# First batch: x normalised into memory of its own, two of its tiles turned ahead of the energies, and the second ctx turned amid the first attention

**Trace summary.** The page is one execution under the profiler, slowest core; times in us unless marked ns, Lnnn a source line. Parts: engine busy times, 40 slices in busy tenths (PEclk is TensorE's granted clock), DMA queues, the critical chain, the costliest instruction groups (busy, mean ns, idle before and its releaser), DMA issues.

```text
span 1013.8 us, 15860 instructions
## 1 busy us (share of the span) xinstructions
PE 982.8 (97%) x5542; PEld 870.0 (86%) x5545; DVE 712.0 (70%) x1444; ACT 552.9 (55%) x1026; POOL 438.1 (43%) x410
## 2 busy tenths in 40 slices
PE   7899999999989999999999999999999999999994
PEld 4688788788878888899999999999998989889894
DVE  5776556366678777777777778777878777777651
ACT  5673343353223666566565666656665556655652
POOL 2202102002003656555666655666565665565432
PEclk9999999999999999999999999999999999999998
DMA  8300210101126588667777777777876788778743
GB/s 300 123 1 23 86 38 22 63 1 50 45 75 201 144 189 189 163 170 177 195 169 170 175 183 178 183 187 172 175 186 168 202 170 198 173 196 175 208 99 47
DMA packets 81697, 143.75 MB, mean 142 GB/s; under 512 B 7720, under 2 KB 42792, under 8 KB 81616
## 3 DMA queue, kind: packets, MB, share of 16 engines
q0 software_dynamic: 23264, 53.90, 29.3%
q1 hardware_dynamic: 57776, 87.77, 27.4%
q10 hardware_dynamic: 576, 1.05, 0.3%
HBM read 107.94 MB, written 34.75 MB: 141 GB/s over the span
## 4 chain that ended last, share of the span: by engine, by line
PE 82%; DVE 9%; ACT 4%; issue 3%; DMA 1%; DVEq 0%; POOLq 0%; POOL 0%; SPq 0%; ACTq 0%
PE bank L1640 22%; PE bank L1641 22%; PE bank L1642 22%; PE bank L1958 4%; PE bank L1905 4%; PE bank L1660 2%; PE bank L1817 1%; PE bank L1983 1%; PE bank L1984 1%; DVE e_full L1099 1%; ACT e_full L717 1%; PE bank L1739 1%; DMA prob<-in_L_ffn_wg_router 1%; DVE x_sb L1174 1%; ACT ehT L994 1%
## 5 line engine op out<-in xcount | busy, mean ns | idle before, releaser
L615 POOL DMA_INDIRECT out<-ys,add_idx x115 | 271.9, 2364 | 193.2 <-ACT ys L961 167.9
L1640 PE MATMUL bank<-eT,e_full 128*128 128x384 f32 (+11 forms) x512 | 177.9, 348 | 0.0
L1641 PE MATMUL bank<-eT,e_full 128*128 128x384 f32 (+11 forms) x512 | 175.4, 343 | 0.0
L1642 PE MATMUL bank<-eT,e_full 128*128 128x384 f32 (+11 forms) x512 | 175.4, 343 | 0.0
L597 POOL DMA_INDIRECT eg<-xn_rows,idx x96 | 105.1, 1095 | 48.4 <-POOL idx L592 21.5
L1640 PE MATMUL bank<-e_down,ehT 128*128 128x512 f32 (+1 forms) x288 | 113.5, 394 | 1.8 <-DVE ehT L1569 1.8
L1641 PE MATMUL bank<-e_down,ehT 128*128 128x512 f32 (+1 forms) x288 | 112.8, 392 | 0.0
L1642 PE MATMUL bank<-e_down,ehT 128*128 128x512 f32 (+1 forms) x288 | 112.4, 390 | 0.0
L1641 PEld LDWEIGHTS bank<-eT,e_full 128*128 128x128 f32 x512 | 96.4, 188 | 2.2
L1640 PEld LDWEIGHTS bank<-eT,e_full 128*128 128x128 f32 x512 | 96.2, 188 | 2.3
L1642 PEld LDWEIGHTS bank<-eT,e_full 128*128 128x128 f32 x512 | 96.2, 188 | 1.1
(11 more groups left out here) (240 smaller groups left out, 2255.4 us busy)
## 6 DMA issues: line engine op xcount, KB each, us to landing
raw<-in_L_ffn_w_gate SPq DMA_DIRECT2D x32, 704.0 KB, 6.1
raw<-in_L_ffn_w_up SPq DMA_DIRECT2D x32, 704.0 KB, 4.4
raw<-in_L_ffn_w_down SPq DMA_DIRECT2D x32, 512.0 KB, 4.6
raw<-in_L_ffn_w_down SPq DMA_DIRECT2D x32, 192.0 KB, 5.1
out<-x_sb SPq DMA_DIRECT2D x16, 256.0 KB, 2.0
xn_rows<-xn SPq DMA_DIRECT2D x14, 256.0 KB, 2.0
x_sb<-in_x SPq DMA_DIRECT2D x3, 1024.0 KB, 10.1
ctx_sb<-in_ctx SPq DMA_DIRECT2D x4, 512.0 KB, 5.1
```

Of the source, the lines that this page charges most:

```text
L615: pool.indirect_dma_start(out=out_rows, in_=ys[j][0:rows, :], in_offset=None, out_offset=bass.IndirectOffsetOnAxis(ap=add_of(q, j)[0:rows, ...
L1640: pe.matmul(ps, lhs[0], rhs[0], start=start, stop=False)
L1641: pe.matmul(ps, lhs[0], rhs[1], start=False, stop=False)
L1642: return pe.matmul(ps, lhs[1], rhs[0], start=False, stop=stop)
```

**Old kernel.**

- median of 3 runs: 1015.76 us (1015.43 to 1015.95)
- the profiled execution's own time: 1015.64 us
- its span in the profile: 1013.8 us
- mean granted TensorE clock: 0.994
- PE busy: 982.8 us (97%)
- DVE busy: 712.0 us (70%)
- ACT busy: 552.9 us (55%)
- POOL busy: 438.1 us (43%)
- chain that ended last, by engine: PE 82%, DVE 9%, ACT 4%, issue 3%, DMA 1%

**Task.**

```python
def attention(x, ctx, Wq, bq, Wk, bk):          # per batch: x [512, 512], ctx [512, 256]
    query, key = ctx @ Wq.T + bq, ctx @ Wk.T + bk            # [512, 128]
    prob = softmax(query @ key.T, axis=-1)                   # [n, m]
    return einsum("ln,mn->lm", layernorm(x), prob)

x = x + tanh(g_xattn) * attention(x, ctx, ...)   # 4 batches
x = x + tanh(g_ffn) * moe(layernorm(x))                      # 32 experts, top 6, and a shared expert
```

**Patch.** The first batch's normalised x gets memory of its own (`xl_first_sb`, over memory that the shared expert's hidden rows use later), so it needn't wait for the queries and keys. Its statistics are finished in two halves. Tiles 0 and 1 are normalised ahead of the query and key splits on ScalarE and turned ahead of the energies on TensorE. All four probability tiles of the first batch are scaled on VectorE, each behind its own sum, instead of two on each engine. Batch 1's ctx is turned between the second and the third attended product, and split there. The fillers are placed anew.

```diff
@@ -121,6 +121,7 @@
         h_home.close()
         more_home = ExitStack()
         xn_more = more_home.enter_context(nc.sbuf_tensor("xn_more", [P, 2, D], F32))
+        xl_first_sb = more_home.enter_context(nc.sbuf_tensor("xl_first_sb", [P, LT, D], F32))
         more_home.close()
         ehT = sb("ehT", [P, KF, 2 * MAIN], F32R)
         eh = [sb(f"eh{i}", [P, MAIN]) for i in range(KF)]
@@ -229,6 +230,7 @@
         idx_of = lambda q, j: S["idx"][q][:, j:j + 1]
         add_of = lambda q, j: S["add_idx"][q][:, j:j + 1]
         x_tile = lambda t: x_sb[:, t % RING, :]
+        xl_tile = lambda f, lt: A["xl"][:, lt, :] if f else xl_first_sb[:, lt, :]
         xn_tile = lambda f, lt: xn_more[:, lt - 2, :] if f == 0 and lt >= 2 else A["xn"][lt % 2][:]
 
 
@@ -575,12 +577,13 @@
                 pool.tensor_tensor(A["shift"][:, lo:lo + n], A["neg_mean"][:, lo:lo + n], A["rstd"][:, lo:lo + n],
                                    ALU.mult).then_inc(rstd_done, 1)
 
-            inv_std(0, 0, LT)
+            inv_std(0, 0, 2)
+            inv_std(1, 2, 2)
             for r in range(B):
                 for lt in range(LT):
-                    inv_std(r * (LT + 1) + 1 + lt, LT + lt, 1)
+                    inv_std(r * (LT + 1) + 2 + lt, LT + lt, 1)
                 if r + 1 < B:
-                    inv_std((r + 1) * (LT + 1), 0, LT)
+                    inv_std((r + 1) * (LT + 1) + 1, 0, LT)
 
 
             def index_add(e, q):
@@ -748,8 +751,8 @@
 
             def norm_x(f, lt):
 
-                act.wait_ge(rstd_done, (1 + LT) * f + 1)
-                act.activation(A["xl"][:, lt, :], x_tile(f * LT + lt), ACT.Identity, bias=A["shift"][:, lt:lt + 1],
+                act.wait_ge(rstd_done, (1 + LT) * f + 2 if f else 1)
+                act.activation(xl_tile(f, lt), x_tile(f * LT + lt), ACT.Identity, bias=A["shift"][:, lt:lt + 1],
                                scale=A["rstd"][:, lt:lt + 1]).then_inc(xl_done, 1)
 
             def soft(f, mt):
@@ -764,7 +767,7 @@
                                scale=A["r_row"][:, mt:mt + 1]).then_inc(prob_done, 1)
 
             def norm_x2(f, lt):
-                act.wait_ge(rstd_done, f * (1 + LT) + 2 + lt)
+                act.wait_ge(rstd_done, f * (1 + LT) + 3 + lt)
                 if f or lt < 2:
                     act.wait_ge(xn_stored[lt % 2], 16 * (1 + (LT // 2) * f + lt // 2))
                 act.activation(xn_tile(f, lt), x_tile(f * LT + lt), ACT.Identity,
@@ -816,24 +819,20 @@
             round_unit(3, 1, A["routT"][:, 0:KD, 0, :], KD * E, lambda v: v.rearrange("p (c e) -> p c e", e=E))
             act.wait_ge(small_loaded, 16 * 4)
             act.activation(tanh_g[:], g_raw[:], ACT.Tanh).then_inc(tanh_done, 1)
+            norm_x(0, 0)
             qk_hi_part(0, 0)
+            norm_x(0, 1)
             qk_hi_part(0, 1)
-            norm_x(0, 0)
-            norm_x(0, 1)
+            x_hi(0, 0)
+            x_hi(0, 1)
             soft(0, 0)
             soft(0, 1)
-            x_hi(0, 0)
+            x_hi(0, 2)
             soft(0, 2)
-            x_hi(0, 1)
+            x_hi(0, 3)
             soft(0, 3)
-            norm_prob(0, 0)
-            norm_prob(0, 1)
-            x_hi(0, 2)
-            x_hi(0, 3)
             for mt in range(LT):
                 att_hi(0, mt)
-            ctx_hi(1, 0)
-            ctx_hi(1, 1)
             for t in range(KS):
                 gate_up_hi(t)
             for r in range(B):
@@ -871,6 +870,8 @@
                         route_exp(r - 1, lt)
                 norm_x2(r, 0)
                 if r == 0:
+                    ctx_hi(1, 0)
+                    ctx_hi(1, 1)
                     down_hi(0)
                     down_hi(1)
                 norm_x2(r, 1)
@@ -1139,6 +1140,14 @@
                     ins = dve.bn_aggr(A["mv"][:, lt, :], A["stats"][:, lt, :])
                 ins.then_inc(stats_done, 1)
 
+            def stats_first(lo):
+
+                dve.wait_ge(stat_link, bn_count[0])
+                dve.nop(nofuse=True)
+                for lt in range(lo, lo + 2):
+                    ins = dve.bn_aggr(A["mv"][:, lt, :], A["stats"][:, lt, :])
+                ins.then_inc(stats_done, 1)
+
             def qk_lo_part(f, j):
                 dve.wait_ge(qk_hi, 2 * f + j + 1)
                 dve.scalar_tensor_tensor(A["qkT"][1][:, j, :], bank[2 + j][:], A["b_qk"][:, j:j + 1],
@@ -1156,9 +1165,8 @@
 
             def norm_first(lt):
 
-                dve.wait_ge(rstd_done, 1)
-                dve.wait_ge(qk_psum, 2)
-                dve.tensor_scalar(A["xl"][:, lt, :], x_tile(lt), A["rstd"][:, lt:lt + 1], A["shift"][:, lt:lt + 1],
+                dve.wait_ge(rstd_done, 2)
+                dve.tensor_scalar(xl_tile(0, lt), x_tile(lt), A["rstd"][:, lt:lt + 1], A["shift"][:, lt:lt + 1],
                                   ALU.mult, ALU.add).then_inc(xl_first, 1)
 
             def norm_prob_first(mt):
@@ -1390,33 +1398,37 @@
             ctx_lo(0, 0)
             ctx_lo(0, 1)
             stats_part(0, 0)
+            stats_part(0, 1)
+            stats_first(0)
             rest_unit(2, 0, A["wqkT"][0][:].rearrange("p a c d -> p (a c) d"),
                       A["wqkT"][1][:].rearrange("p a c d -> p (a c) d"), shape=chunks)
             rest_unit(3, 1, A["routT"][:, 0:KD, 0, :], A["routT"][:, 0:KD, 1, :], KD * E,
                       lambda v: v.rearrange("p (c e) -> p c e", e=E))
-            for lt in range(1, LT):
-                stats_part(0, lt)
-            stats_x(0)
+            stats_part(0, 2)
+            stats_part(0, 3)
+            stats_first(2)
             qk_lo_part(0, 0)
+            norm_first(2)
             qk_lo_part(0, 1)
-            norm_first(2)
+            x_lo(0, 0)
+            x_lo(0, 1)
             row_max(0, 0)
             row_max(0, 1)
             norm_first(3)
             row_max(0, 2)
+            recip(0, 0)
+            norm_prob_first(0)
             row_max(0, 3)
-            x_lo(0, 0)
-            x_lo(0, 1)
-            for mt in range(LT):
-                recip(0, mt)
+            x_lo(0, 2)
+            recip(0, 1)
+            norm_prob_first(1)
+            x_lo(0, 3)
+            recip(0, 2)
             norm_prob_first(2)
+            recip(0, 3)
             norm_prob_first(3)
-            x_lo(0, 2)
-            x_lo(0, 3)
             for mt in range(LT):
                 att_lo(0, mt)
-            ctx_lo(1, 0)
-            ctx_lo(1, 1)
             gate_up_lo(0)
             gate_up_lo(1)
             dve.wait_ge(tanh_done, 1)
@@ -1465,6 +1477,9 @@
                     add_attended(r, lt)
                     if r + 1 < B:
                         stats_part(r + 1, lt)
+                    if r == 0 and lt == 1:
+                        ctx_lo(1, 0)
+                        ctx_lo(1, 1)
                     if first:
                         down_lo(2 + lt)
                 if r == 0:
@@ -1680,7 +1695,7 @@
                     pe.wait_ge(xl_first, lt - 1)
                 else:
                     pe.wait_ge(xl_done, f * LT + lt + 1 - (2 if f else 0))
-                turn(f, f"x{lt}", [A["xl"][:, lt, c * P:(c + 1) * P] for c in range(KD)])
+                turn(f, f"x{lt}", [xl_tile(f, lt)[:, c * P:(c + 1) * P] for c in range(KD)])
 
             def energy(f, mt):
 
@@ -1692,10 +1707,10 @@
                         [A["qkT"][s][:, 1, :] for s in range(2)], True, True).then_inc(energy_done, 1)
 
             def turn_prob(f, mt):
-                if f == 0 and mt >= 2:
-                    pe.wait_ge(prob_first, mt - 1)
+                if f == 0:
+                    pe.wait_ge(prob_first, mt + 1)
                 else:
-                    pe.wait_ge(prob_done, f * LT + mt + 1 - (2 if f else 0))
+                    pe.wait_ge(prob_done, (f - 1) * LT + mt + 1)
                 turn(f, f"att{mt}", [A["prob"][mt][:, c * P:(c + 1) * P] for c in range(KD)])
 
             def attend(f, lt):
@@ -1835,17 +1850,16 @@
             ins.then_inc(tp_psum, 1)
             keep_clock(3)
             queries_keys(0)
-            keep_clock(3)
+            turn_x(0, 0)
+            turn_x(0, 1)
+            keep_clock(2)
             for mt in range(LT):
                 energy(0, mt)
-            for lt in range(LT):
-                keep_clock((0, 2, 3, 3)[lt])
-                turn_x(0, lt)
+            turn_x(0, 2)
+            turn_x(0, 3)
             for mt in range(LT):
-                keep_clock((4, 0, 3, 3)[mt])
+                keep_clock((1, 2, 3, 2)[mt])
                 turn_prob(0, mt)
-            turn_ctx(1, 0)
-            turn_ctx(1, 1)
             keep_clock(2)
             for r in range(B):
                 shared = r > 0
@@ -1870,6 +1884,9 @@
                     shared_gate_up(r - 1, 5)
                 for lt in range(LT):
                     attend(r, lt)
+                    if r == 0 and lt == 1:
+                        turn_ctx(1, 0)
+                        turn_ctx(1, 1)
                 if shared and r + 1 < B:
```

**Predicted.** The prediction took VectorE and two banks, not TensorE, to pace the ladder before the first attention. 2.8 us gained less 0.9 given back took 1015.8 to 1013.9 us, 8 in 10 between 1012.7 and 1015.4.

**Effect.** The kernel needs nearly the same time, 0.21% less.

The changed kernel takes 1013.98 us (median of 15 runs, 1011.82 to 1015.47) against 1016.28 us of the kernel before in the same comparison (15 runs, 1014.51 to 1018.34). The ratio is 0.9979, with a 95% interval of 0.9972 to 0.9986: 2.1 us faster, 1.4 to 2.8. The medians lie 2.3 us apart.

The account below looks back on a forecast made before the run.

Parts of the forecast that it names:

- What bounds the stretch: Ladder of small turns before the first attention, first 42 us: VectorE and the two banks set the pace, not TensorE.
- the four splits of the probabilities: Between energies and attended products: four VectorE splits at 0.69 us and their hand-overs to TensorE set the new stretch.
- The gain ahead of the attended products: Two x units leave the stretch between energies and products; products start from 27.1 us, 2.8 us earlier.
- What is given back: Two ctx turns, 0.45 us of issue each, between second and third attended product on a gapless TensorE: 0.9 us lost.
- The later energies: norm_x on ScalarE ahead of query and key copies, plus a GpSimd wait: energies near 15.7 instead of 15.03 us.
- The sum: Whole kernel: 2.8 us gained less 0.9 given back is 1.9 us, 1015.8 to 1013.9 us.
- The way to the other side: Granted clock falls at the start of the products, costing 11 us, time about 1025 us; slower given 0.07.

**Why the prediction was right, and the term that it left out.**

The main cause of the 2.1 us is that two of the four units of x (turned by TensorE, split by ScalarE and VectorE, which frees one of two banks) no longer stand between the energies and the attended products. With those two units alone put back behind the energies the kernel took 1015.58 us, ratio to before 0.9999, and the stretch from the first energy to the first attended product grew from 11.26 to 13.57 us at full clock; it was 14.82 before the change.

Point by point:

- **What bounds the stretch.** The prediction said: VectorE and the two banks, in a relay of small units, and not TensorE. TensorE it is not: in the changed kernel it still idles 1.26 us for a bank at 21.65. Of VectorE this is true of the changed kernel, where it has no gap of note from 16.13 to 25.07 us and the chain that ended last stays on it from 15.00 to 24.48. It isn't true of the kernel before. There, from the first x split to the last (18.53 to 23.66 us), the chain spends 3.6 us on ScalarE, in the high parts of the splits, the exponentials and the scaling of probability tiles 0 and 1 (1.33 us), and 1.5 us on VectorE. The prediction also named the four splits of the probabilities, 0.69 us each, as what sets the new stretch; they are 2.8 of its 11.26 us, and row maxima, scalings and the splits of x fill most of the rest.
- **The gain ahead of the attended products.** Forecast: energies at 15.7, products at 27.1, so 11.4 us between them instead of 14.82. Measured 11.26. Going from the kernel before, the 3.56 us come in three steps: the ctx turns taken out, in the kernel before, gave 0.76 us (14.06); the rest of the change with the x units still late gave 0.49 more (13.57); the x units ahead of the energies gave 2.31 (11.26). The steps depend on their order. With the x units early and the ctx turns moved but the scaling as before, the stretch was 13.41 us, 0.65 less than with the ctx turns alone moved, and 11.92 when fillers kept the clock up. Two things no run shows: the x units moved alone in the kernel before, and what the new places of the fillers do within the 0.49.
- **What is given back.** Forecast 0.9 us for the two ctx turns amid the attended products. Measured 0.83 us: from the first attended product to the projections of batch 1 it took 12.26 us before and 13.09 after. The turns' move is a wash: undone in the changed kernel the ratio was 0.9978, made alone in the kernel before 1.0002.
- **The later energies.** Forecast 0.67 us later, for the normalisations on ScalarE ahead of the query and key copies and for a wait for GpSimd. From the first query product to the first energy it is 4.78 us against 4.62, 0.16 later. What made it less is read and not shown. The prediction gave no price for GpSimd's group of four operations; on four columns it took 1.99 us before (13.02 to 15.01), on two 1.68 (11.05 to 12.73), and the power in it 0.74 us instead of 1.06.
- **The term that the sum left out.** The statistics of tiles 0 and 1 are now finished ahead of VectorE's part of the query and key weights. These are the high part on ScalarE and the rest on VectorE, first before the change, then after it:

```profile
9.04 0.60 ACT L692 ACTIVATE wqkT<-bank 128x512 fp32r<-128x512 f32 x1 [1.71 <-PE bank L1829]
9.67 0.69 DVE L1065 TENSOR_TENSOR wqkT<-bank,wqkT 128x512 fp32r<-128x512 f32 x1 [0.91 <-ACT wqkT L692]
...
9.75 0.60 ACT L695 ACTIVATE wqkT<-bank 128x512 fp32r<-128x512 f32 x1 [1.16 <-PE bank L1844]
10.78 0.66 DVE L1066 TENSOR_TENSOR wqkT<-bank,wqkT 128x512 fp32r<-128x512 f32 x1
```

  ScalarE's part ended at 10.35 us and VectorE's began at 10.78; before, the two were 0.03 us apart (9.64, 9.67). That is 0.4 us that the prediction's sum did not have. In the four other profiled executions with this order the gap was 0.1 to 0.7 us. In all five VectorE's part began 4.76 or 4.77 us behind the start of the eight ctx turns, so there it is the chain through the ctx turns and VectorE's own list that sets it. The gap also hangs on these turns being slow (1.94 us in all five, 1.07 in the execution of the kernel before). With the opening of before, VectorE would start the statistics at 8.07 and be through 1.55 us later (9.23 to 10.78 in the changed kernel), at 9.62, no later than ScalarE's 9.64: by this estimate the term is nothing where the turns are quick. No run had this order alone, so its price is read and not shown.
- **The sum.** Energies to projections 27.08 to 24.35, a gain of 2.73; less 0.16 and less about 0.4 for the statistics is 2.2 us, beside the measured 2.1 (1.4 to 2.8). The forecast was 1.9: the energies' delay was taken 0.5 us too large, and up to 0.4 us for the statistics was missing, and the two nearly cancel. That part of the agreement is luck. So is part of that between the forecast 1013.9 us and the measured 1013.98: the forecast started from 1015.8 us, and the kernel before took 1016.28 in the comparison.
- **The way to the other side.** The prediction feared that the granted clock would fall at the start of the products. In the changed kernel it stayed at 1.00 in every stretch looked at from 10 to 42 us. The fear was not empty: with probability tiles 0 and 1 scaled on ScalarE, behind the last exponential, TensorE idled 2.74 us, the clock fell to 0.50 (1.2 of 2.4 GHz) from 23.1 to 26.6 us, and the kernel took 1015.23 us, ratio 0.9992. With ten more filler products in that gap and nothing else changed the clock stayed at 1.00, and it took 1013.97 us, ratio 0.9985. The Trainium skill says in "TensorE: Matmul & The Clock Gate", in its part on the HAM clock gate, that an array left idle is gated to 1.2 GHz and that activity releases it; by that, this case agrees, at 0.50 behind the gap and 1.00 without it.

The scaling of the probabilities on VectorE, the rival for the main cause, is worth 0.66 us by itself at full clock (11.92 against 11.26). It mattered more, 1.49 us, by keeping TensorE's gap short; the same could be had from fillers.

Of the whole difference the two profiled executions show only 1.2 us (spans 1013.8 and 1012.6). That of the changed kernel reached its first query product 1.08 us later, and the projections of batch 1 came 1.49 us sooner instead of 2.57; what follows them took 0.3 us longer. Of the 1.08 us, 0.40 is the gap described above. The other 0.7 is that ScalarE's part of the weights began at 9.75 instead of 9.04 us, as TensorE's turns of them ran later and slower:

```profile
5.57 1.07 PE L1660 MATMUL bank<-ident,ctx_sb 128*128 128x128 f32 x8 [0.61 <-DMA ctx_sb<-in_ctx]
...
6.02 1.94 PE L1675 MATMUL bank<-ident,ctx_sb 128*128 128x128 f32 x8 [1.06 <-DMA ctx_sb<-in_ctx]
...
8.34 0.66 PE L1829 MATMUL bank<-ident,prob 128*128 128x128 f32 x4 [1.27 <-DMA prob<-in_L_ffn_wg_router]
...
8.61 1.10 PE L1844 MATMUL bank<-ident,prob 128*128 128x128 f32 x4
```

The eight ctx turns took 1.94 us in all five experiments too, also where the opening was that of the kernel before, so the slower turns are no work of the change.

**What to carry to other kernels.**

In a stretch that is a relay over a few buffers, count the units that stand between its first and last mark and look for those whose input is there earlier; moving two of eight out was worth 2.3 us here. In the code what had stopped it was that their memory was shared with an operand still being read, and that their statistics were finished together with those of the other two tiles. Moving work of TensorE from ahead of a full stretch into it gained nothing here, though the gap ahead of it closed (0.8 us gained, 0.83 given back). Where a reordering leaves TensorE idle, look at the granted clock behind the gap before blaming the order: 2.7 us of idleness cost another 1.5 us in slower turns, and fillers brought it back.

**What the runs showed of the hardware.**

- The granted clock fell to 0.50 behind an idle gap of 2.74 us that followed dense matmuls, and not behind the gap of 1.26 us in the changed kernel.
- The opening runs at half pace until a moment that differs between executions. The seven filler products at the start took 3.17 us in every profiled execution, and eleven of them 2.54 us at full clock later on. Eight 128x128 turns took 1.07 us in one execution and 1.94 us in six others, and in one of these the query products were about 0.43 us apart up to 14.25 us and 0.23 from there. The trace's record of the granted clock begins with an entry of 1.00, at 4.9 us in the execution with the quick turns, at 7.6 to 9.9 us in five others, and at 14.2 us in the one with the slow query products. Ahead of that entry the record is empty, and the profile's views print 1.00 there. So slow matmuls of the opening lie ahead of the first recorded grant of the full clock in all seven; why that grant comes at such different times stays open.
